# Third layer's cross-attention: f32 scores become three fp32r passes over rounded halves

**Profile.** How to read it: one execution, slowest core, us unless ns; L and a number is a source line. 1 busy time by engine, 2 the same in 40 slices (tenths; PEclk the granted TensorE clock), 3 DMA queues, 4 the chain that set the end, 5 groups by cost and what they waited for, 6 DMA issues and landing times.

```text
span 2392.0 us, 41182 instructions
## 1 busy us (share of the span) xinstructions
PE 2313.8 (97%) x16032; PEld 1883.7 (79%) x16032; DVE 1567.3 (66%) x4240; ACT 1274.8 (53%) x2172; POOL 654.0 (27%) x720
## 2 busy tenths in 40 slices
PE   6979999999999999799999999999999999999999
PEld 4857999999999895456666666556899999999988
DVE  3256777777777656667777777414777777777764
ACT  2135555555555543257777777412555555555553
POOL 0045343444443224200000000011544434343330
PEclk8889999999999999889999999999999999999999
DMA  8730111111211110010000000310021211111010
GB/s 266 196 93 17 46 43 46 43 51 38 59 30 43 55 36 21 1 52 27 27 26 25 25 21 2 126 35 4 17 59 30 59 39 50 46 43 46 27 54 16
DMA packets 36131, 115.96 MB, mean 48 GB/s; under 512 B 4618, under 2 KB 18546, under 8 KB 35938
## 3 DMA queue, kind: packets, MB, share of 16 engines
q1 hardware_dynamic: 33474, 101.04, 13.9%
q10 hardware_dynamic: 2464, 12.29, 2.1%
HBM read 112.40 MB, written 0.92 MB: 47 GB/s over the span
## 4 chain that ended last, share of the span: by engine, by line
PE 90%; ACT 5%; DVE 3%; DMA 2%; issue 0%; ACTq 0%; SPq 0%; DVEq 0%
PE bank L1045 20%; PE bank L1032 19%; PE bank L1059 12%; PE bank L1779 7%; PE bank L576 7%; PE bank L1766 3%; PE bank L2018 3%; PE bank L1792 3%; ACT n_scores L1876 3%; PE bank L672 2%; PE bank L1748 2%; PE bank L2031 2%; PE bank L869 1%; PE bank L1752 1%; PE bank L1226 1%; PE bank L1071 1%
## 5 line engine op out<-in xcount | busy, mean ns | idle before, releaser
L1095 ACT CAST p_T_high<-bank 125x512 fp32r<-125x512 f32 x672 | 350.7, 595 | 515.8 <-PE bank L1059 515.8
L1152 DVE TENSOR_TENSOR p_T_low<-bank,p_T_high 125x512 fp32r<-125x512 f32 x672 | 422.6, 685 | 257.6 <-ACT p_T_high L1095 257.6
L1118 DVE CUSTOM_DVE_ANT_0 scores<-bank,mask 128x500 f32<-128x500 f32 x672 | 418.5, 673 | 0.8 <-PE bank L1032 0.8
L1105 ACT ACTIVATE scores<-scores,row_max 128x1500 f32<-128x1500 f32 x224 | 353.4, 1578 | 2.7 <-DVE row_max L1123 2.7
L1045 PE MATMUL bank<-p_T_high,keys_nat_high 125*128 125x256 f32 (+1 forms) x1152 | 346.0, 300 | 1.7 <-ACT inverse L1102 1.7
L1045 PE MATMUL bank<-p_T_high,keys_nat_low 125*128 125x256 f32 (+1 forms) x1152 | 346.3, 301 | 0.0
L1045 PE MATMUL bank<-p_T_low,keys_nat_high 125*128 125x256 f32 (+1 forms) x1152 | 346.2, 300 | 0.0
L1059 PE MATMUL bank<-ident,scores 128*125 128x128 f32 x2688 | 331.1, 273 | 2.7 <-ACT scores L1105 2.7
L1059 PEld LDWEIGHTS bank<-ident,scores 128*125 128x125 f32 x2688 | 318.2, 187 | 5.7 <-ACT scores L1105 5.7
L1911 DVE CUSTOM_DVE_ANT_0 n_scores<-bank,n_zeros 112x500 f32<-112x500 f32 x384 | 237.5, 675 | 95.7 <-PE bank L1766 95.7
L1032 PE MATMUL bank<-keys_T_high,q_stage_high 128*128 128x500 f32 x672 | 280.1, 417 | 0.0
(11 more groups left out here) (236 smaller groups left out, 3512.7 us busy)
## 6 DMA issues: line engine op xcount, KB each, us to landing
ctx_T<-in_ctxT SPq DMA_DIRECT2D x32, 750.0 KB, 4.2
ctx_nat<-in_ctx SPq DMA_DIRECT2D x32, 672.0 KB
q_and_o<-in_ctxT SPq DMA_DIRECT2D x16, 750.0 KB, 9.9
n_ctx_T<-in_ctxT SPq DMA_DIRECT2D x16, 750.0 KB, 4.2
q_and_o<-in_ctx ACTq DMA_DIRECT2D x16, 672.0 KB
mask_bytes<-in_mask SPq DMA_DIRECT2D x32, 187.5 KB, 5.2
weights<-in_L_W SPq DMA_DIRECT2D x4, 1024.0 KB, 6.7
ctx_nat<-in_ctx SPq DMA_DIRECT2D x32, 78.0 KB
```

Source lines behind the costliest of these rows:

```text
L1095: e.copy(PTs[0][g % 2][0:KP, 4 * c:4 * c + 4, lo:lo + 128], psum[3 + c][0:KP, :].rearrange("p (k r) -> p k r", k=4)).then_inc(s_eh, 1)
L1105: e.activation(SB[s % 2], SB[s % 2], ACT.Exp, bias=mx[:, s % 4, 3:4], accum_out=mx[:, s % 4, 4:5]).then_inc(s_ex, 1)
L1118: e.tensor_tensor_reduce(out=SB[u % 2][:, c * CHK:(c + 1) * CHK], in0=psum[c][:, 0:CHK], in1=mb[:, c * CHK:(c + 1) * CHK], scale=1.0, scal ...
L1152: e.tensor_tensor(low, psum[3 + c][0:KP, :].rearrange("p (k r) -> p k r", k=4), high.bitcast(F32), ALU.subtract).then_inc(s_el, 1)
```

**Old kernel.**

- time, median of three: 2390.26 us
- time of the profiled execution: 2393.81 us
- its span: 2392.0 us
- TensorE matmul busy: 2313.8 us (97%)
- VectorE busy: 1567.3 us (66%)
- ScalarE busy: 1274.8 us (53%)
- GpSimd busy: 654.0 us (27%)
- the changed stage, first to last score matmul: 1024.3 to 1496.4 us
- granted TensorE clock from 1100 to 1460 us: 1.00

**Computes.**

```python
ci = rms_norm(hidden_states, ln_post_cross_w)
cq = heads(ci @ cq_w, NH, CHD)              # NH = 16, CHD = 8
ckv = encoder_outputs @ ckv_w               # the context: 16 x 1500 x 128
ck, cv = jnp.split(ckv, 2, axis=-1)
ck, cv = (heads(ck, NH, CHD), heads(cv, NH, CHD))
cctx = sdpa(cq, ck, cv, causal=False)       # softmax(q k / sqrt(8)) v
hidden_states = hidden_states + cctx @ cdense_w
```

**Modification.** Queries and keys of this layer are split in a rounded part (fp32r, "high") and the rest ("low"). GpSimd makes the masked queries, rounds them, and subtracts, in three steps. ScalarE writes the rounded keys from PSUM, and VectorE then subtracts them from the same bank; ScalarE keeps value products 3 and 5, VectorE product 4. A slot's scores are three passes over the four strips: high queries by high keys, high by low, low by high. Nine score tiles stand in place of ten, and tiles are laid out anew.

```diff
@@ -188,10 +188,12 @@
         KNs = [KN_high, [sbuf(f"keys_nat_low{i}", KT * C, F32R, scope=att) for i in range(2)]]
         att.close()
         narrow = ExitStack()
-        n_scores = [sbuf(f"n_scores{i}", KEYS, scope=narrow) for i in range(10)]
+        n_scores = [sbuf(f"n_scores{i}", KEYS, scope=narrow) for i in (0, 1, 8, 3, 4, 5, 6, 7, 2)]
+        n_scores[2], n_scores[8] = n_scores[8], n_scores[2]
+        CK_low = [sbuf("n_keys_low0", KEYS, F32R, scope=narrow)]
         n_p_T = [x.rearrange("p (r k n) -> p r k n", r=4, k=KT)
                  for x in (sbuf("n_p_T", 4 * KT * QUAD, scope=narrow), QO_flat[:, 0:4 * KT * QUAD])]
-        n_q = [sbuf(f"n_q{i}", QUAD, scope=narrow) for i in range(2)]
+        n_q_high = [sbuf(f"n_q_high{i}", QUAD, F32R, scope=narrow) for i in range(2)]
         n_zeros = sbuf("n_zeros", CHK, BF16, scope=narrow)
         n_st = sbuf("n_stats", 2 * 4 * 5, scope=narrow).rearrange("p (a r x) -> p a r x", a=2, r=4)
         n_rc = sbuf("n_recip", 2 * 8, scope=narrow).rearrange("p (a u) -> p a u", a=2)
@@ -199,10 +201,14 @@
         n_own = sbuf("n_own", QUAD, scope=narrow)
         n_sum = sbuf("n_sum", S, scope=narrow)
         n_rows = sbuf("n_recip_rows", S, scope=narrow)
-        CK = [sbuf(f"n_keys{i}", KEYS, scope=narrow) for i in range(2)]
+        CK_high = [sbuf(f"n_keys_high{i}", KEYS, F32R, scope=narrow) for i in range(2)]
         KT2 = [sbuf(f"n_ctx_T{i}", KEYS, scope=narrow) for i in (1, 0)][::-1]
         CV = [x.rearrange("p (k c) -> p k c", k=KT) for x in
               [sbuf(f"n_values{i}", KT * C, scope=narrow) for i in range(2)] + [QO_flat[:, 12672:12672 + KT * C]]]
+        CK_low.append(sbuf("n_keys_low1", KEYS, F32R, scope=narrow))
+        n_q_low = [sbuf(f"n_q_low{i}", QUAD, F32R, scope=narrow) for i in range(2)]
+        n_q = sbuf("n_q", QUAD, scope=narrow)
+        CK, n_qs = [CK_high, CK_low], [n_q_high, n_q_low]
         narrow.close()
         def w3(lo, k, n):
@@ -1679,7 +1685,12 @@
         def n_prod_out(b, i):
-            return (s_n_prod_act, 3 * b + i // 2 + 1) if i % 2 else (s_n_prod_dve, 3 * b + i // 2 + 1)
+
+            return (s_n_prod_act, 5 * b + (4 if i == 3 else 5)) if i in (3, 5) else (
+                s_n_prod_dve, 4 * b + min(i, 3) + 1)
+
+        def n_keys_high(b, i):
+            return s_n_prod_act, 5 * b + i + 1
         def n_scored(s, r):
             return s_n_sc, 4 * s + r + 1
@@ -1705,11 +1716,11 @@
             on.wait_ge(*n_fill_out(quad, upto - 1 if upto % 4 == 3 else upto))
         def n_unit(quad, r):
-            return n_scores[(4 * quad + r) % 10]
+            return n_scores[(4 * quad + r) % 9]
         def n_last_in(k):
-            return max(u for u in range(4 * QUADS) if u % 10 == k)
+            return max(u for u in range(4 * QUADS) if u % 9 == k)
         def n_fills_of(s):
@@ -1755,16 +1766,25 @@
             def scores(s):
                 b, hh, c = s // 6, s % 6 // 3, s % 3
-                on.wait_ge(s_n_q, b + 1)
+                on.wait_ge(s_n_q, 3 * b + 3)
                 on.wait_ge(*n_prod_out(b, c))
                 for r in range(4):
                     if s:
                         on.wait_ge(*n_maximum(s - 1, r))
                     else:
                         on.wait_ge(*n_prod_out(0, r))
-                    rows = slice(32 * r, 32 * r + 32)
-                    e.matmul(psum[r][0:PAIR, 0:CHK], n_q[b % 2][rows, PAIR * hh:PAIR * hh + PAIR],
-                             CK[b % 2][rows, c * CHK:(c + 1) * CHK], start=True, stop=True).then_inc(s_n_sc, 1)
+                    scores_pass(b, hh, c, r, 0, 0)
+                for r in range(4):
+                    scores_pass(b, hh, c, r, 0, 1)
+                for r in range(4):
+                    scores_pass(b, hh, c, r, 1, 0).then_inc(s_n_sc, 1)
+
+            def scores_pass(b, hh, c, r, i, j):
+
+                rows = slice(32 * r, 32 * r + 32)
+                return e.matmul(psum[r][0:PAIR, 0:CHK], n_qs[i][b % 2][rows, PAIR * hh:PAIR * hh + PAIR],
+                                CK[j][b % 2][rows, c * CHK:(c + 1) * CHK],
+                                start=(i + j == 0), stop=(i == 1))
             def fill(quad, t):
                 r, x = t // 3, t % 3
@@ -1838,21 +1858,36 @@
                     for t in TILES[1][:-1]:
                         pe_cd(e, on, t)
-        def n_product_out(e, on, b, i):
-            at_bank = n_prod_bank(b, i)
+        def n_keys_out(on, b, i):
+
             on.wait_ge(s_n_prod, 6 * b + i + 1)
+            if b >= 2:
+                on.wait_ge(*n_scored(6 * (b - 1) - 1, 3))
+            return n_prod_bank(b, i)[:, 0:CHK], slice(i * CHK, (i + 1) * CHK)
+
+        def n_values_out(on, b, i):
+            on.wait_ge(s_n_prod, 6 * b + i + 1)
+            if b >= 3:
+                on.wait_ge(s_n_pv, b - 2)
+            return (CV[b % 3][0:KP, 4 * (i - 3):4 * (i - 2), :],
+                    n_prod_bank(b, i)[0:KP, :].rearrange("p (k c) -> p k c", k=4))
+
+        def act_product_out(e, on, b, i):
             if i < 3:
-                if b >= 2:
-                    on.wait_ge(*n_scored(6 * (b - 1) - 1, 3))
-                dst, src = CK[b % 2][:, i * CHK:(i + 1) * CHK], at_bank[:, 0:CHK]
-            else:
-                if b >= 3:
-                    on.wait_ge(s_n_pv, b - 2)
-                dst = CV[b % 3][0:KP, 4 * (i - 3):4 * (i - 2), :]
-                src = at_bank[0:KP, :].rearrange("p (k c) -> p k c", k=4)
-            if i % 2:
+                src, at = n_keys_out(on, b, i)
+                e.copy(CK_high[b % 2][:, at], src).then_inc(s_n_prod_act, 1)
+            elif i != 4:
+                dst, src = n_values_out(on, b, i)
                 e.copy(dst, src).then_inc(s_n_prod_act, 1)
-            else:
+
+        def dve_product_out(e, on, b, i):
+            if i < 3:
+                src, at = n_keys_out(on, b, i)
+                on.wait_ge(*n_keys_high(b, i))
+                e.tensor_tensor(CK_low[b % 2][:, at], src, CK_high[b % 2][:, at].bitcast(F32),
+                                ALU.subtract).then_inc(s_n_prod_dve, 1)
+            elif i == 4:
+                dst, src = n_values_out(on, b, i)
                 e.tensor_copy(dst, src).then_inc(s_n_prod_dve, 1)
         def n_fill(e, on, quad, t):
@@ -1876,8 +1911,8 @@
                 e.activation(unit, unit, ACT.Exp, bias=n_st[0:PAIR, quad % 2, r, 3:4],
                              accum_out=n_st[0:PAIR, quad % 2, r, 4:5]).then_inc(s_n_ex, 1)
-            for i in (1, 3, 5):
-                n_product_out(e, on, 0, i)
+            for i in range(6):
+                act_product_out(e, on, 0, i)
             for s in range(SLOTS + 7):
                 done = s // 3 - 1
                 quad, ts = n_fills_of(s)
@@ -1888,8 +1923,8 @@
                         n_fill(e, on, quad, t)
                 if 0 <= done < QUADS and s % 3 == 0:
                     exp(done, 1)
-                for b, i in n_products_of(s)[1:]:
-                    n_product_out(e, on, b, i)
+                for b, i in n_products_of(s):
+                    act_product_out(e, on, b, i)
                 if s == SLOTS + 3:
                     act_masked_rows(e, on, post_norm, 0)
                 b, lo = n_sums_of(s)
@@ -1903,7 +1938,7 @@
                 quad, c = s // 3, s % 3
                 for r in range(4):
                     on.wait_ge(*n_scored(s, r))
-                    n = 4 * quad + r - 10
+                    n = 4 * quad + r - 9
                     if n >= 0:
                         on.wait_ge(*n_filled(n // 4, 3 * (n % 4) + 2))
                     if quad >= 2:
@@ -1937,8 +1972,8 @@
             late_residuals = [TILES[0][0:2], TILES[0][2:3], TILES[0][3:4], (), (), (), ()]
             on.wait_ge(s_n_zero, 1)
-            for i in (0, 2, 4):
-                n_product_out(e, on, 0, i)
+            for i in range(6):
+                dve_product_out(e, on, 0, i)
             for s in range(SLOTS + 7):
                 quad, ts = n_fills_of(s)
                 if s % 3 == 0 and 0 <= s // 3 - 2 < QUADS:
@@ -1948,11 +1983,13 @@
                 if s < SLOTS:
                     maxima(s)
                 for b, i in n_products_of(s)[0:1]:
-                    n_product_out(e, on, b, i)
+                    dve_product_out(e, on, b, i)
                 if 0 <= quad < QUADS:
                     n_fill(e, on, quad, ts[3])
+                for b, i in n_products_of(s)[1:]:
+                    dve_product_out(e, on, b, i)
                 if s >= SLOTS and late_residuals[s - SLOTS]:
-                    on.wait_ge(*n_filled(n_last_in(9) // 4, 3 * (n_last_in(9) % 4) + 2))
+                    on.wait_ge(*n_filled(n_last_in(2) // 4, 3 * (n_last_in(2) % 4) + 2))
                     dve_residual(e, on, cd_prod, None, post_norm, late_residuals[s - SLOTS])
                 if s == SLOTS + 3:
                     dve_rows(e, on, post_norm, 0)
@@ -1968,17 +2005,24 @@
         def pool_narrow(e, on):
```

(17 more changed lines are left out.)

**Forecast.** TensorE's chain was taken as the bound, with ScalarE only around two exponentials. Saving 0.2 us over 96 slots gives 20 us; 13 remain after ScalarE-limited slots, less 3 for late copies and start: 2380 us, range 2358 to 2405.

**Outcome.** Change in run time: -0.23%.

The kernel after takes 2384.79 us (median of nine runs, 2382.79 to 2389.03) against 2390.86 us before: ratio 0.9977, 95% interval 0.9968 to 0.9987. That is 6.1 us less. The profiled execution has a span of 2381.8 us, 10.2 us less than the profile of before.

A forecast was written before the change was run, and what follows sets the result against it.

The forecast's parts named there:

- the forecast side: Whole kernel: faster, chance 0.58, against same 0.16 and slower 0.26.
- TensorE sets the pace except near the slots with two exponentials: Third layer's cross-attention, 96 slots of some 4.9 us: TensorE paces; ScalarE takes over only around two exponentials, 1221.8 to 1225.7 us.
- three fp32r passes are shorter than one f32 matmul: Slot scores: three passes 0.68 against 0.85 us, so scores go from 1.04 to about 0.83 us, 20 us over 96 slots.
- Two of six slots keep little of it: Two of six slots are near ScalarE's limit (two exponentials of 1.53 us, three fill copies), so 13 us of gain remain.
- Three microseconds for late fill copies and a longer start: Stage's fill copies and start: 3 us taken off the gain, with three GpSimd steps instead of one.
- VectorE's wait for the rounding: Fills: VectorE waits for ScalarE's rounding ahead of its own fill copy, whose bank the next slot's second fill needs.
- the nine tiles: Score tiles: nine should not bind, as the fill freeing a tile is issued ahead of the maximum needing it.
- the feared side: Slot scores: twelve weight loads at the old 0.13 us each take 1.56 us, 0.5 more a slot; about 2440 us.

**Why the prediction was right on the side and the range, and where it missed.**

The measured 2384.8 us lies in the forecast range of 2358 to 2405 us, and faster was the forecast side, but the gain is 6.1 us where about 10 were forecast. A slot here is one of 96 rounds of the stage, six a batch: scores, two fills (transposes that ScalarE and VectorE copy out), a product or part of the sums, two more fills, and another product or part of the sums.

- **TensorE sets the pace except near the slots with two exponentials, and three fp32r passes are shorter than one f32 matmul: right, a little less than forecast.** In the kernel before, exponentials cut to 1000 of 1500 keys shorten a batch from 30.08 to 29.51 us, and only in slots 1 and 4; the other four were TensorE's. The forecast scaled a slot's scores from 1.04 to 0.83 us by the rows of an f32 product and of the wide attention's scores; they measured 0.86 to 0.88 us. That is 0.17 us a slot, not 0.2, and 16 us over 96 slots, not 20.
- **Two of six slots keep little of it: the step that failed.** Those two, slots 1 and 4 with two exponentials in ScalarE's chain, keep nothing, as forecast; but slot 2 keeps nothing either, and slot 3 half. A batch fell from 30.08 to 29.67 us, by 0.41 us where six slots' scores lost 1.02. From the ninth slot to the last that is 5.8 us, against 13 forecast for the whole stage. The main cause is ScalarE: from the last thing that it gets from TensorE in one slot, through a copy and one or two exponentials of 1.54 us, to the first fill copy of the next slot, its chain is as long as before, and the third fill of that next slot waits for the copy. In slots 1, 2 and 4 this wait grew from 0.63, 0.55 and 0.71 us to 0.80, 0.72 and 0.88 us, each by the 0.17 us that the scores gave. With each exponential cut to 1000 of 1500 keys (1130 ns instead of 1546) in both kernels, a batch is 29.51 us with f32 scores and 28.53 us with the three passes. They lie 0.98 us a batch and 15.6 us in all apart: nearly the whole 1.02 us a batch came back. The forecast counted exponentials per slot. In slot 2, with one exponential, the weight load of the third fill had waited for ScalarE already (the 0.55 us), and without cost: the third fill of the f32 kernel started 2.85 us into the slot with full and with cut exponentials. ScalarE's chain was just as long as TensorE's own work there, so any shortening of the scores met that wait.
- **Three microseconds for late fill copies and a longer start: wrong.** With the roundings, subtractions and GpSimd's steps put beside unchanged f32 scores, the period stayed at 30.07 us and the time was 2388.85 us, ratio 0.9991 (0.9976 to 1.0005). With three passes but the keys copied as before, the period was 29.65 us, no shorter than with the side work. VectorE's wait for the rounding and the nine tiles cost nothing that these runs show.
- **Twelve weight loads do not go out slower: the feared side did not come.** Twelve matmuls in 0.87 us are 0.072 us each, where eight took 1.04 us, 0.13 each; the forecast time of 2440 us needed the old pace.
- **Not in the forecast: the granted clock at the stage's two ends.** In the profiles the first eight slots took 31.98 us instead of 38.29, with the clock at 0.96 instead of 0.79 from 1020 to 1060 us; and 4.0 us were lost behind the start of the last slot, where the kernel after ran at 0.50 (1.2 GHz) from 1500 to 1510 us while the kernel before kept 1.00 from 1500 to 1520 us. A second profile of the kernel after had 31.96 us at its start and, behind the start of the last slot, 900.35 us against 900.2: both ends again alike. With three passes and the keys copied as before, the first eight slots took 37.15 us and the clock had 0.74, and with f32 scores and cut exponentials 32.19 us at 0.91, so the early clock does not follow from shorter scores. The loss at the end stood in all three profiles with three passes and full exponentials and in none of the other four, but why the clock fell there is not shown. The executions of the kernel before differ by themselves: 2384.54 us at a mean clock of 0.985 to 2397.13 at 0.979, so how much of the 6.1 us the ends make up is not settled. The even part, from the ninth slot's start to the last one's, is alike in every profile with full exponentials: 427.2 to 427.4 us in the three with three passes, 433.1 and 433.2 in the two with f32 scores.

**What to carry to other kernels.**

A pace-setting engine that is busy 98% of a stretch (411.40 of 420 us here) can still be tied at several points of its loop to another engine's chain that is no shorter than its own. Before costing a cut, compare for each slot the time from what the second engine receives to what it gives back with the pace-setter's own work between the same two points; the cut pays only up to the smallest difference. A chain that names only the pace-setter does not rule this out: here the wait stood inside the pieces of its own fills, which were 0.17 us longer, and cutting the other engine's work showed it. Where it stops paying, shorten that chain (here, four exponentials in three slots) together with the cut.

**What the runs showed of the hardware.**

The strips of 32 partitions run at once: twelve fp32r matmuls of 500 columns take 0.87 us, and one after another at the 0.225 us of the wide attention's (19% of the span over 2016 matmuls) they would take 2.70, an estimate that gives a factor of 3.1. The Trainium skill, "TensorE: Matmul & The Clock Gate", section "Why this matters for your kernels", says that small matmuls on distinct row groups run concurrently and puts four of them at 3.07 times the speed; the trace agrees with 3.1.

TensorE's granted clock fell to 0.50 (1.2 GHz) from 1500 to 1510 us in the kernel after, behind ten microseconds in which it waited for ScalarE's last exponentials and was busy for 7.88; in the kernel before, whose last slots have the same waits, it kept 1.00 (2.4 GHz). Behind these waits the chain of the kernel after has 3.22 us for 32 matmuls of the value sums that took 1.72 us in the kernel before, and the stretch from the last slot's scores to the expert layer's first gate and up products grew from 30.87 to 34.85 us: the fall cost 4.0 us, two thirds of what the even part of the stage had gained. What decides between the two is not shown by these runs.
